# Merging the two softmax-maximum copies, moving the high weight parts to GpSimd, and splitting four experts into three token parts

## The diff under test

Both key heads' maxima are now turned by one product into one block of four partitions (rows 32 to 35), and ScalarE copies the four rows at once. VectorE's copy is gone. For this the keys of the second head have rows of ones at partitions 34 and 35, written once by two GpSimd selects over `Ks` (`ones`). The scaling to the high weight parts goes from ScalarE (four pieces) to GpSimd (eight pieces), the bias limits (`bl`) go from VectorE to GpSimd, and the causal select is done for each half by itself. Four experts instead of two are begun in parts, and in three parts (tiles 3 and 2, tile 1, tile 0) instead of two (tiles 3 to 1, tile 0). All order lists are new; the filler products (`idle`) stand elsewhere in the early part.

```diff
 TENSOR_ORDER = """
-idle.0.2 idle.0.7 xt.B xt.A q.B k r.B v idle.0.3 r.A q.A K.0 pr.B.0 pr.B.1 K.1 M.0.0 idle.0.6 M.0.1 M.0.2 pr.B.2 pr.B.3 M.0.3
+idle.0.2 xt.B q.B r.B xt.A k v r.A q.A idle.0.7 K.0 pr.B.0 pr.B.1 K.1 M.0.0 M.0.1 M.0.2 idle.0.3 pr.B.2 pr.B.3 M.0.3 pr.B.4
...
 POOL_ORDER = """
-pw.B pw.A sel.0.0 sel.0.1 sel.1.0 sel.1.1 pad sel.2.0 sel.2.1 rs.0 sel.3.0 rs.1 sel.3.1 x2l.0 x2l.1 rs.2 x2l.2 rs.3 MN.0 MN.1
-MN.2 MN.3 MN.4 MN.5 MN.6 MN.7 MN.8 MN.9 MN.10 MN.11 MN.12 MN.13 MN.14 MN.15
+pw.B pw.A ones sel.0.0.0 sel.0.0.1 sel.0.1.0 sel.0.1.1 hi.0 sel.1.0.0 hi.1 hi.2 sel.1.0.1 bl hi.3 sel.1.1.0 hi.4 sel.1.1.1
+sel.2.0.0 sel.2.0.1 hi.5 sel.2.1.0 sel.2.1.1 pad hi.6 rs.0 sel.3.0.0 sel.3.0.1 rs.1 sel.3.1.0 sel.3.1.1 x2l.0 x2l.1 rs.2 x2l.2
+rs.3 MN.0 MN.1 MN.2 hi.7 MN.3 MN.4 MN.5 MN.6 MN.7 MN.8 MN.9 MN.10 MN.11 MN.12 MN.13 MN.14 MN.15
...
-SPLIT = 2
+SPLIT = 4
+PART_TILES = ((0, 1), (2,), (3,))
+PARTS = [(e, part) for part in range(len(PART_TILES)) for e in range(SPLIT)]
...
+            def upper_ones():
+                rows = Ks[:, 1].rearrange("p k t -> p (k t)").bitcast(F32)
+                pool.wait_ge(pads, 2)
+                for row in (2, 3):
+                    if row == 3:
+                        pool.wait_ge(ones_set, 1)
+                    pool.first(g.affine_select(out=rows, in_=rows, compare_op=ALU.not_equal, fill=TWO_ONES, base=-MAX_ROW - row,
+                                    pattern=[[0, NKK * S // 2]], channel_multiplier=1)).then_inc(ones_set, 1)
...
+            def high_weights(c):
+                pool.wait_ge(scale_done, 3)
+                q = slice(2 * c, 2 * c + 2)
+                pool.first(g.tensor_scalar(gu_hi[:, q], gu_s[:, q], w_scale[:], None, ALU.mult)).then_inc(high_w[c], 1)
...
-            def select(t, kk):
+            def select(t, kk, half):
-                pool.wait_ge(exp_done, UNITS.index((2 * t + kk, TILES[t], 1)) + 1)
-                diag = probs[:, slot(t, TILES[t]), kk].rearrange("p h (g q) -> p (h g) q", q=P)
+                pool.wait_ge(exp_done, UNITS.index((2 * t + kk, TILES[t], half)) + 1)
+                diag = probs[:, slot(t, TILES[t]), kk, half].rearrange("p (g q) -> p g q", q=P)
...
                 for g in range(NG):
-                    for half in range(2):
-                        row = HALF * half + MAX_ROW
-                        last = pe.first(mm(x_bank[0][row:row + 2, cols(g)], mcast[:, n, half, :, g], ident_bf[:], start=True, stop=True))
+                    last = pe.first(mm(x_bank[0][MAX_ROW:MAX_ROW + MAX_ROWS, cols(g)], mcast[:, n, :, :, g].rearrange("p h c -> p (h c)"), ident_bf[:],
+                              start=True, stop=True))
...
                 if part == 0:
-                    pe.wait_ge(x2l_done, NT - 1)
...
+                for t in PART_TILES[part]:
+                    pe.wait_ge(x2l_done[t], 1)
...
-            def high_weights(c):
-                act.wait_ge(scale_done, 3)
-                q = slice(4 * c, 4 * c + 4)
-                act.first(a.activation(gu_hi[:, q].rearrange("p e w f -> p (e w f)"), gu_s[:, q].rearrange("p e w f -> p (e w f)"), ACT.Copy,
-                             scale=w_scale[:])).then_inc(high_w, 1)
...
             def maxima(n):
-                rows = slice(MAX_ROW, MAX_ROW + 2)
+                rows = slice(MAX_ROW, MAX_ROW + MAX_ROWS)
...
-            def high_maxima(n):
-                dve.wait_ge(x_fill[0], full(f"T.{n}"))
-                rows = slice(HALF + MAX_ROW, HALF + MAX_ROW + 2)
-                dve.first(v.tensor_copy(Qs[rows, GROUPS[n][1], :, cols(tile_of(n))],
-                              x_bank[0][rows].rearrange("p (g q) -> p g q", q=P))).then_inc(x_read[0], 1)
```

More of the change, by code:

```diff
@@ L42 @@
 K_PART = (0, 1, 2, 0, 1, 0)
-MAX_ROW = 32
+MAX_ROW, MAX_ROWS = 32, 4
 HALF = 64
@@ L66 @@
[L66 to L69, removed]
@@ new lines @@
+M.1.6 M.1.7 idle.0.1 pr.A.4 flip M.2.0 pr.A.5 pr.A.6 spread pr.A.7 T.0 M.2.1 M.2.2 M.2.3 T.1 S.0.3.0 M.2.4 M.2.5 S.0.3.1 M.2.6
+S.0.0.0 S.0.0.1 M.2.7 S.0.1.0 M.3.0 M.3.1 S.0.1.1 S.0.2.0 M.3.2 T.2 S.0.2.1 M.3.3 S.1.3.0 M.3.4 S.1.3.1 M.3.5 S.1.0.0 M.3.6
+S.1.0.1 M.3.7 S.1.1.0 M.4.0 S.1.1.1 M.4.1 S.1.2.0 V.0.0 V.0.1 T.3 M.4.2 S.1.2.1 M.4.3 S.2.2.0 S.2.2.1 M.5.0 S.2.0.0 M.5.1
+S.2.0.1 M.5.2 S.2.1.0 S.2.1.1 M.5.3 S.3.2.0 M.6.0 M.6.1 S.3.2.1 S.3.0.0 S.3.0.1 T.4 V.0.2 V.0.3 T.5 S.3.1.0 S.3.1.1 M.7.0
+S.4.1.0 S.4.1.1 V.1.0 T.6 V.1.1 S.4.0.0 oT.0 S.4.0.1 S.5.1.0 M.7.1 S.5.1.1 onT.0 V.1.2 S.5.0.0 S.5.0.1 y.0 S.6.0.0 oT.1 S.6.0.1
@@ new lines @@
+T.7 V.2.0 onT.1 V.2.1 y.1 x2.0 S.7.0.0 S.7.0.1 idle.3.2 oT.2 idle.3.7 onT.2 idle.3.3 x2.1 y.2 V.3.0 lg.0 U.0.0 G.0.0 oT.3 U.1.0
+x2.2 G.1.0 onT.3 G.2.0 U.2.0 y.3 G.3.0 U.3.0 U.0.1 G.0.1 lg.2 G.1.1 U.1.1 lg.1 G.2.1 x2.3 U.2.1 G.3.1 idle.4.5 idle.4.2 U.3.1
+G.0.2 U.0.2 lg.3 rT.0 G.1.2 U.1.2 G.2.2 rT.1 idle.4.4 U.2.2 G.3.2 U.3.2 U.4 U.5 bi.0 bi.1 G.4 rT.2 rT.3 G.5 bi.3 bi.2 D.0 G.6
+D.1 U.6 D.2 D.3 U.7 G.7 D.4 G.8 U.8 G.9 U.9 D.5 D.6 G.10 U.10 D.7 U.11 G.11 G.12 D.8 U.12 D.9 U.13 G.13 D.10 G.14 D.11 U.14 D.12
@@ L88 @@
[L88 to L91, removed]
@@ L150, in filled, with turns @@
 def filled(job):
-    return READERS * (X_OF_SIDE[side(job)].index(job) + 1)
-def full(job):
     return X_OF_SIDE[side(job)].index(job) + 1
 def free(job):
-    return READERS * X_OF_SIDE[side(job)].index(job)
-SPLIT = 2
[L164 to L171, removed]
-def last_of_bank(e, part):
[L176 to L180, removed]
+    return X_OF_SIDE[side(job)].index(job)
+SPLIT = 4
+PART_TILES = ((0, 1), (2,), (3,))
+PARTS = [(e, part) for part in range(len(PART_TILES)) for e in range(SPLIT)]
+TOKENS = {None: slice(0, S)}
+for part, tiles in enumerate(PART_TILES):
+    TOKENS[part] = slice(P * min(TILES[t] for t in tiles), P * (max(TILES[t] for t in tiles) + 1))
+def turns(e, part=None):
+    if e >= SPLIT:
+        return len(PARTS) + e - SPLIT + 1
+    return PARTS.index((e, len(PART_TILES) - 1 if part is None else part)) + 1
+def last_of_bank(e, part):
+    if e >= SPLIT:
+        return turns(e - 2)
+    return turns(e, part) - 2 if SPLIT > 1 and turns(e, part) > 2 else 0
 class Queue:
@@ L293, in build @@
             sem(n) for n in ("wqkv_in", "con_in", "selq_in", "selk_in", "wo_in", "moe_in", "gu_in", "dn_in"))
-        init, const_rdy, pads, still_rdy = sem("init"), sem("const_rdy"), sem("pads"), sem("still_rdy")
+        init, const_rdy, pads, ones_set, still_rdy = (sem(n) for n in ("init", "const_rdy", "pads", "ones_set", "still_rdy"))
         done = {job: sem("done_" + job.replace(".", "_")) for job in START_JOBS}
@@ L302, in build @@
         sc_mm, exp_done, causal, pv_mm, o_ev = sem("sc_mm"), sem("exp_done"), sem("causal"), sem("pv_mm"), sem("o_ev")
-        rden_done, st2_done, mv2_done, ve2_done, rs2_done, x2n_done, x2l_done, last_x2l = (
-            sem(n) for n in ("rden_done", "st2_done", "mv2_done", "ve2_done", "rs2_done", "x2n_done", "x2l_done", "last_x2l"))
+        rden_done, st2_done, mv2_done, ve2_done, rs2_done, x2n_done = (
+            sem(n) for n in ("rden_done", "st2_done", "mv2_done", "ve2_done", "rs2_done", "x2n_done"))
+        x2l_done = [sem(f"x2l_done{t}") for t in range(NT)]
         lg_done, top_done, first_done, diff_done, cut_done, lexp_done, chosen_done, wsel_done, lsum_done, lrec_done, rt_done = (
@@ L308, in build @@
                              "lsum_done", "lrec_done", "rt_done"))
-        sum_done, all_done, top_w, scale_done, high_w, low_w, biases = (
-            sem(n) for n in ("sum_done", "all_done", "top_w", "scale_done", "high_w", "low_w", "biases"))
+        sum_done, all_done, top_w, scale_done, low_w, biases = (
+            sem(n) for n in ("sum_done", "all_done", "top_w", "scale_done", "low_w", "biases"))
+        high_w = [sem(f"high_w{c}") for c in range(E // 2)]
         gate_mm, up_mm, relu_done, low_done, clip_done, glu_done, act_done, down_mm, acc_done, y_rdy, out_done = (
@@ L386, in low_inputs @@
                 pool.wait_ge(x_read[t % 2], filled(f"x2.{t}"))
-                pool.first(g.tensor_tensor(x2hl[:, 1, cols(i)], x2s[:, cols(i)], x2hl[:, 0, cols(i)], ALU.subtract)).then_inc(x2l_done, 1)
+                pool.first(g.tensor_tensor(x2hl[:, 1, cols(i)], x2s[:, cols(i)], x2hl[:, 0, cols(i)], ALU.subtract)).then_inc(x2l_done[t], 1)
             def clip(e):
-                pool.wait_ge(low_done, relus(e))
+                pool.wait_ge(low_done, turns(e))
                 pool.first(g.tensor_scalar(low[:, e % RING], low[:, e % RING], 2 * LIMIT, None, ALU.min)).then_inc(clip_done, 1)
-            stages = {"pw": first_deviation, "pad": pad_logits, "sel": select, "rs": deviation, "x2l": low_inputs, "MN": clip}
+            stages = {"pw": first_deviation, "ones": upper_ones, "bl": bias_limits, "hi": high_weights, "pad": pad_logits, "sel": select, "rs": deviation, "x2l": low_inputs, "MN": clip}
             for job in POOL_ORDER:
@@ L731, in heads @@
             def heads(t):
-                act.wait_ge(x_fill[t % 2], full(f"onT.{t}"))
```

(43 more changed lines are left out.)

81 lines of the change are left out of this document (41 added, 40 removed).

## What the kernel has to compute

```python
x = L0_attn_x                                     # (8, 512, 128) f32
q, k, v = ln(x) @ wq, ln(x) @ wk, ln(x) @ wv      # rope on q and k
scores = einsum('bshd,bthd->bhst', q, k) / sqrt(8)
attn = softmax(where(causal, scores, -inf))
x = x + (attn @ v) @ wo
h = ln(x)                                         # 128 wide
topv, topi = top_k(h @ router_w + router_b, 4)
gate, up = (h @ gate_up_proj + gate_up_bias)[..., ::2], [..., 1::2]   # all 16 experts
act = (clip(up, -7, 7) + 1) * glu(min(gate, 7))
x = x + sum_e score[e] * (act[e] @ down_proj[e] + down_bias[e])
```

## Baseline

| what | value |
|---|---|
| time, median of 3 runs | 115.22 us (115.16 to 115.64) |
| profiled execution | 115.9 us, span 114.0 us on the slowest core |
| busy: TensorE, VectorE, ScalarE, GpSimd | 101.4, 94.2, 85.5, 43.7 us |
| shares of the chain that ended last | VectorE 42%, TensorE 33%, ScalarE 8% |
| first row maximum of the unbroken VectorE part of that chain; its end | 19.90 us; about 55 us |
| ScalarE idle in 30 to 60, 60 to 75 and 75 to 105 us | 2.8, 3.2 and 1.2 us (sums over 5 us slices) |

### Profiler output for the unedited kernel

One profiled execution on the slowest core, in us unless ns is written; L12 is line 12 of the kernel. 1 busy time (PEld: TensorE's weight loads), 2 busy tenths in 40 slices (PEclk: granted clock), 3 DMA queues, 4 the chain that ended last, 5 costly groups with the idle time before them and its releaser, 6 DMA issues.

```text
span 114.0 us, 2207 instructions; the slowest of 8 cores (112.4 to 114.0 us)
## 1 busy us (share of the span) xinstructions
PE 101.4 (89%) x744; PEld 60.9 (53%) x748; DVE 94.2 (83%) x272; ACT 85.5 (75%) x165; POOL 43.7 (38%) x50
## 2 busy tenths in 40 slices
PE   4979479989899999999799969999999999999830
PEld 1357256747443445524245346744676776876630
DVE  0466886999999999999875678999898999699780
ACT  4012582699699999998589289999999997999600
POOL 6820000000031212403245722089838782994900
PEclk9999976999999999999999999999999999999995
DMA  1899998500000000000000000000000000000003
GB/s 47 138 250 332 307 336 243 222 3 3 0 6 0 0 0 0 6 0 0 0 0 0 0 0 6 3 0 0 0 6 0 0 0 0 3 3 0 6 0 92
DMA packets 2603, 5.74 MB, mean 50 GB/s; under 512 B 656, under 2 KB 2080, under 8 KB 2336
## 3 DMA queue, kind: packets, MB, share of 16 engines
q1 hardware_dynamic: 2592, 5.60, 16.9%
HBM read 5.33 MB, written 0.26 MB: 49 GB/s over the span
## 4 chain that ended last, share of the span: by engine, by line
DVE 42%; PE 33%; ACT 8%; issue 5%; DMA 3%; POOL 2%; POOLq 2%; DVEq 0%; SPq 0%; ACTq 0%
DVE negmax L910 19%; PE ps_s L592 9%; DVE gu_lo L902 5%; DVE Qs L917 4%; DMA X<-x 3%; PE ps_o L534 3%; PE ps_m L644 3%; ACT glu L761 3%; ACT low L771 3%; PE ps_x L644 3%; PE ps_o L600 2%; POOLq L215 2%; PE ps_o L644 2%; DVE acts L997 2%; POOL low L392 1%
## 5 line engine op out<-in xcount | busy, mean ns | idle before, releaser
L392 POOL TENSOR_SCALAR low<-low 128x512 f32<-128x512 f32 x16 | 25.7, 1604 | 11.6 <-ACT low L771 10.8
L377 POOL TENSOR_SCALAR_AFFINE_SELECT probs<-probs 128x1024 f32<-128x1024 f32 x8 | 9.3, 1161 | 44.8 <-ACT probs L725 44.8
L725 ACT ACTIVATE probs<-ps_s 128x512 f32<-128x512 f32 x40 | 21.5, 608 | 0.9 <-PE ps_s L520 0.6
L592 PE MATMUL ps_s<-x2hl,gu_hi 128*128 128x512 f16 (+2 forms) x72 | 19.4, 355 | 0.0
L910 DVE TENSOR_REDUCE negmax<-ps_m 128x1 f32<-128x512 f32 (+3 forms) x30 | 18.2, 634 | 1.0 <-PE ps_m L493 0.9
L520 PE MATMUL ps_s<-Qs,Ks 128*128 128x512 bf16 x40 | 13.8, 382 | 0.4 <-ACT Qs L698 0.3
L771 ACT ACTIVATE low<-ps_s,up_b,w_neg 128x512 f32<-128x512 f32 (+2 forms) x18 | 13.0, 733 | 0.7 <-DVE acts L997 0.2
L761 ACT ACTIVATE glu<-ps_s,gate_b,w_neg 128x512 f32<-128x512 f32 (+2 forms) x18 | 12.7, 732 | 1.0 <-DVE acts L997 0.8
L997 DVE SCALAR_TENSOR_TENSOR acts<-low,glu 128x512 f32<-128x512 f32 x16 | 11.2, 713 | 2.3 <-POOL low L392 1.5
L592 PE MATMUL ps_s<-x2hl,gu_lo 128*128 128x512 f16 (+2 forms) x36 | 12.6, 355 | 0.0
L776 ACT ACTIVATE glu<-glu,limit 128x512 f32<-128x512 f32 x16 | 11.3, 729 | 0.1
(11 more groups left out here) (170 smaller groups left out, 191.5 us busy)
## 6 DMA issues: line engine op xcount, KB each, us to landing
gu_s<-gate_up SPq DMA_DIRECT2D x1, 2048.0 KB, 15.1
dn_s<-down SPq DMA_DIRECT2D x1, 1024.0 KB, 15.5
selq_s<-sel_q SPq DMA_DIRECT2D x1, 768.0 KB, 9.3
con<-consts SPq DMA_DIRECT2D x1, 640.5 KB, 6.7
X<-x SPq DMA_DIRECT2D x2, 128.0 KB, 3.2
out<-y_out SPq DMA_DIRECT2D x4, 64.0 KB, 1.6
selk_s<-sel_k SPq DMA_DIRECT2D x1, 192.0 KB, 7.1
w_s<-w_qkv SPq DMA_DIRECT2D x1, 176.0 KB, 4.3
```

Source lines behind the costliest of these rows:

```text
L392: pool.first(g.tensor_scalar(low[:, e % RING], low[:, e % RING], 2 * LIMIT, None, ALU.min)).then_inc(clip_done, 1)
L592: last = pe.first(mm(bank[:, at], w[:, e, which, :], x2hl[:, xp, at], start=(k == 0), stop=(k == 2)))
L725: act.first(a.activation(probs[:, slot(t, j), kk, half, :], ps_s[:, s % SCORE_BANKS, :], ACT.Exp)).then_inc(exp_done, 1)
```

## Expected

VectorE and ScalarE were taken to bound the attention stage together, ScalarE once VectorE is lighter. Net 1.2 us of ScalarE work, about 3 us of its idle time and slightly shorter selects gave about 4.2 us: 111.0 us, range 108.3 to 113.8.

## Timing with the edit

The edit saved 2.7% of the run time.

The changed kernel takes 112.29 us (111.83 to 112.75, four runs) where the kernel before, run beside it, takes 115.43 us (115.16 to 115.64): a ratio of 0.973, interval 0.9678 to 0.9782, so 3.1 us less. The profiled execution took 112.75 us, with spans of 109.8 to 111.1 us on the eight cores. Executions in the chip's slower state (one die behind the other at a lower clock, or over 1.5% above the fastest of the same kernel), four in all, are left out of every time here; with the one among them the kernel of experiment 6 reads 114.3 us, the figure that two expectations use, instead of 113.99.

A forecast was written before the change was run, and what follows sets the result against it.

The forecast's parts named there:

- The attention stage hangs on VectorE alone, and ScalarE takes over once the copies are gone: Attention stage: VectorE holds the chain from 19.9 to about 55 us; once about 6.7 us lighter, ScalarE is the limit.
- ScalarE loses 1.2 us of work net: ScalarE's balance: high weight parts leaving save 4.6 us, Relu pieces bring 3.4 us back, net 1.2 us saved.
- The extra Relu pieces: Expert stage on ScalarE: splitting four experts in three costs about 4.8 us more, against about 1.4 us now: 3.4 us.
- About 3 of 7.2 us of ScalarE's idle time vanish, partly because the first experts fill the router stretch: ScalarE, 30 to 105 us: earlier maxima and first experts waiting for two token tiles remove about 3 us of idle time.
- Halved selects help slightly: End of the attention stage: halved causal selects shorten the last step into the values slightly; no separate size given.
- GpSimd has room: GpSimd takes eight high weight pieces at an estimated 1.6 us, 13 us in all, and has room for them.
- The strongest contrary case: Maxima chain: long GpSimd pieces delay VectorE's small casts eight times; with extra Relus 116.5 us; chance of slower 0.07.

The follow-up runs named there:

- experiment 6: New order lists up to the first logits and merged maxima, high parts on ScalarE, whole selects, against the kernel before: median 113.99 us, ratio 0.9851.

## Afterwards

### Why the prediction was right in sum and wrong about the place

The forecast was 111.0 us (108.3 to 113.8), 4.2 us less than before. Measured were 112.29 us, 3.1 us less: the direction and the range held. The terms that make up the sum don't hold one by one, so that it came this close is in part luck.

**The main cause.** The attention stage became 2.3 us shorter (31.4 to 29.1 us from the start of the first exponential to that of the last, on every core), while the part after it stayed as it was (48.7 and 48.5 us). Three parts of the change share the gain, each by taking something off the chain of waits: VectorE's copies, a splitting step held beside a whole select, and ScalarE's high weight pieces. That stretch goes from 31.4 to 30.5 us with the maxima merged and the new order lists, to 29.7 us with the causal selects halved as well, and to 29.1 us with the high weight parts and the bias limits on GpSimd. In spans of cores at full clock, a mean granted clock of 0.985 or more, these steps are 112.9 to 111.9, to 111.0 and to 109.9 us. The shares hold for this order of the steps; others give others. The three token parts add nothing: with the expert stage put back alone the kernel took 112.52 us, and its cores 109.9 us, as with the whole change.

**The attention stage hangs on VectorE alone, and ScalarE takes over once the copies are gone: half right.** The forecast read the chain of waits on the slowest core, where VectorE holds it without a break. In the same trace six of the eight cores have TensorE at the head of the chain, with 45 to 51%, and the stage is as long on them. TensorE was busy for 5.00 of the 5 us from 40 us on, beside ScalarE's 4.95 and VectorE's 4.84, and the forecast left it out; its filler products don't explain that, for none runs between 28 and 61 us. So TensorE's list was next. With the merge alone, VectorE's reductions came to 2.3% of the chain between 30 and 60 us, TensorE's score and value products to 30.3% and 22.5%, and TensorE was busy for 9.7 of 10 us or more. So 5.6 us of copies were worth 1.1 us of the stage and 0.85 us on a core at full clock (112.8 to 111.95 us). ScalarE comes onto the chain later: in the new lists, with the maxima merged, its exponentials are 16.8% of that chain and two of its high weight pieces 6.9%, 2.1 us. With nothing but these pieces moved to GpSimd, the selects still whole, ScalarE is off the chain and the stage 0.8 us shorter (30.5 to 29.7 us). That is the one place where the runs show ScalarE's load as the limit.

**ScalarE loses 1.2 us of work net: about right, by terms that were both too large.** From 30 us to the last Gelu its work fell from 70.0 to 68.1 us, in sums over slices of 5 us, which is 1.9 us. The high parts were priced at 4.6 us; moved alone they took 3.7 us off its busy time (85.5 to 81.8 us). The extra Relu pieces were priced at 3.4 us; with the expert stage put back its busy time is 81.0 us instead of 83.7, so they cost 2.7 us. The forecast summed groups of instructions, and these overlap at their edges: ScalarE's groups add up to about 93 us in the kernel before, against 85.5 us busy. And the forecast's own piece prices (0.45, 0.45 and 0.55 us for a whole 0.78) make four experts' splits 5.4 us, not 4.8, which would have left 0.6 us net. The copy of four rows cost 588 ns, as that of two had.

**About 3 of 7.2 us of ScalarE's idle time vanish, partly because the first experts fill the router stretch: this step failed.** Its idle time from 30 us to the last Gelu fell by 1.0 us only (7.45 to 6.45 us). The router stretch did fill, from 3.77 to 5.00 us of the 5 us from 65 us on, but with Relu pieces that are extra work; putting the old expert stage back took 2.7 us of work off ScalarE and changed the time by 0.2 us, inside the spread of the runs. The term was priced at one engine, as if a gap filled there were time saved at the end.

**Halved selects help slightly: undervalued.** They took 0.8 us out of the stage and 0.9 us out of the full-clock cores, 111.9 to 111.0 us. The forecast saw in them only an earlier value product. The traces show another effect beside it: beside a whole select of 1.09 us a small splitting cast on VectorE took 1.09 us instead of 0.17 us, on the chain, near the end of the stage. With halves the longest such step took 0.60 us, and none is on the chain, though all sixteen together took 3.8 us with whole selects and 3.9 us with halves. So it matters which step is held, not the sum. How much an earlier value product gives was not separated.

**GpSimd has room: true of its busy time, 58.6 us, but not of its neighbours.** The strongest contrary case was that its long pieces delay VectorE's small casts and that this gives 116.5 us. It is real: under the old lists, with whole selects, moving the high parts alone gave 117.61 us (ratio 1.0162) and an attention stage of 33.3 us, and with the maxima merged as well a median of 116.62 us. In the kernel before no splitting step was held (0.17 us at most), with the high parts moved the longest took 1.07 us. On full-clock cores the move cost 1.55 us on top of the merge there (111.95 to 113.5 us). Under the new lists it gained 0.2 us with whole selects (111.9 to 111.7 us): the stage became 0.8 us shorter, 30.5 to 29.7 us, and the part after it up to 0.7 us longer (48.7 to 49.4 us). With the selects halved too, the pieces and two low weight parts placed anew and the bias limits moved, it gained 1.1 us. So the prediction had the hazard and gave it too little weight as a condition. The change escapes it by its order and by its shorter selects.

**The new order lists were not priced at all.** With all the old work they cost 2.4 us (115.3 us against 112.9), with longer waits of TensorE and VectorE for each other around the copies that the change removes. With the merge they came out even with the old ones at full clock (111.9 and 111.95 us). They pay where GpSimd's pieces come in, 113.5 against 111.7 us. The places of the copies in the run with the lists alone were chosen for it, so its 2.4 us is not a price of the lists as such.

**What stays open.** The merge alone shows 0.85 us on full-clock cores and 0.1 us in the time (115.57 to 115.42 us), since the slowest core decides and 32 of 80 core records had a clock below 0.985, with a median of 113.2 us. In the kernel before it was 37 of 152 beside it, in the changed kernel 3 of 32. Whether the places of the filler products in the new lists make low clocks rarer was not tried by itself. Nor was the change run with the old two copies of the maxima and all the rest.

### What to carry to other kernels

Ask of each engine that loses work which in-order list limits next, and price the gain by that list: here 5.6 us off VectorE's list were 0.85 us, for TensorE came next. Read the chain of waits on more than the slowest core: here it named VectorE on two cores and TensorE on six. A short VectorE step can be held beside a GpSimd instruction for as long as that runs, 1.09 us instead of 0.17 us here, and it costs time where the held step is on the chain. So cut the GpSimd instruction, or place it, before moving more work to GpSimd. When the metric is the slowest of eight cores, compare the cores at equal clock too, or a part worth 0.85 us reads as nothing.

### What the runs showed of the hardware

A VectorE subtract of 128x8 with both inputs in SBUF took 0.17 us alone and up to 1.09 us beside a GpSimd select of 1.10 us; the cast next to it, with one input, reached 0.58 us in that run and 1.09 us in another. VectorE's reductions from PSUM stayed at 0.69 us or less. Beside a GpSimd scaling of 1.56 us a subtract took 0.63 us. The long products of the experts on VectorE took 808 ns on average in the changed kernel instead of 713, and 696 ns with the expert stage put back; why was not followed up.

Four partitions cost ScalarE as much as two: 588 ns for 4x512 and for 2x512.

The granted clock differs between cores that run the same program. These are the lines of TensorE's busy tenths and granted clock in 40 slices of the span, on the slowest core, of the kernel before:

```profile
PE   4979479989899999999799969999999999999830
...
PEclk9999976999999999999999999999999999999995
```

and of the changed kernel:

```profile
PE   4957979999999999999899998889999999999840
...
PEclk9999589999999999999999999999999999999998
```

In both the clock falls within the first 20 us, after a slice in which TensorE was busy for four or five tenths. In the kernel before, other cores had such a slice too and kept their clock. A core below 0.985 was 0.8 us longer in the kernel before (113.6 against 112.8 us, medians) and 1.2 us longer in the changed one (111.1 against 109.9 us). The loss lies before the first exponential: in the changed kernel that begins at 30.4 us on core 5, whose granted clock averaged 0.66 between 10 and 15 us (partly at the lower of its two levels), and at 29.2 us on core 6, where it stayed at 1.00, and the stretches after it are equally long on both.
